# One 2-byte copy of a feed-forward weight, made in memory, as the source of its four loads

## The diff under test

A scratch tensor of 2-byte numbers is added in memory. While the gate stage's slabs are fetched, each of eight fetches is followed by a DMA on the same queue that copies one of the eight w3 slabs from memory to memory and converts it. All 32 later loads of w3 slabs read the copy; ahead of each, GpSimd waits for the eight copies.

```diff
+    w3_b = D("w3_b", [8, 128, 4096], BF16, kind="Internal").ap()
...
+    s_w3b = sem("s_w3b")
...
         if key[0] == "s":
-            return w3_d[4 * key[2] + key[3]]
+            return w3_b[4 * key[2] + key[3]]
         return wo_d[key[2]]
...
             fetch_wait(pool, 4 + k)
             slot, _ = ring(4 + k, 5)
             pool.dma_start(wbuf[slot], w12_d[k]).then_inc(s_w[slot], 16)
+            if 4 <= k < 12:
+                pool.dma_start(w3_b[k - 4], w3_d[k - 4]).then_inc(s_w3b, 16)
         for k, (key, _) in enumerate(plan.fetch):
             fetch_wait(pool, 20 + k)
+            if key[0] == "s":
+                pool.wait_ge(s_w3b, 128)
             slot, _ = ring(20 + k, 5)
             pool.dma_start(wbuf[slot], fetch_src(key)).then_inc(s_w[slot], 16)
```

## The program it belongs to

```python
xn = layernorm(x)                                  # x: [4, 4096, 1024]
# attention: 16 heads, two softmax maps each
q, k, v = xn @ Wq.T, xn @ Wk.T, xn @ Wv.T
aw = softmax(q k^T * 32**-0.5)
aw = aw[:, :, 0] - lam * aw[:, :, 1]
attn = rmsnorm(aw @ v) * g * (1 - LAMBDA_INIT)
a = attn @ Wo.T
# feed-forward network, width 4096
h = silu((xn @ w1.T) * s1) * ((xn @ w2.T) * s2)
h = gelu((h @ h1.T) * sh1)
h = gelu((h @ h2.T) * sh2)
f = (h @ w3.T) * s3                                # w3: [1024, 4096]
out = x + a + f
```

## Baseline

| what | value |
|---|---|
| time, median of 3 runs | 4342.98 us (3940.61 to 4468.53) |
| the profiled execution's own time | 3940.84 us |
| span of its slowest core (core 6) | 3939.3 us |
| TensorE (PE) busy | 3811.4 us (97%) |
| VectorE (DVE) busy | 2799.6 us (71%) |
| ScalarE (ACT) busy | 2705.2 us (69%) |
| chain that ended last: PE / DMA | 90% / 6% |
| w3 slab loads (`wb<-w3m`) | 32 of 1024 KB as written, 10.0 us to landing |
| first w3 load issued | 1454.3 us |
| memory read / written by all cores' records | 789.19 MB / 50.33 MB |

### Its profile

One profiled execution on the slowest core, in us unless ns is written; L12 is line 12 of the kernel. 1 busy time (PEld: TensorE's weight loads), 2 busy tenths in 40 slices (PEclk: granted clock), 3 DMA queues, 4 the chain that ended last, 5 costly groups with the idle time before them and its releaser, 6 DMA issues.

```text
span 3939.3 us, 62208 instructions; the slowest of 8 cores (3914.9 to 3939.3 us)
## 1 busy us (share of the span) xinstructions
PE 3811.4 (97%) x21634; PEld 1524.6 (39%) x21634; DVE 2799.6 (71%) x1912; ACT 2705.2 (69%) x2687; POOL 172.0 (4%) x338
## 2 busy tenths in 40 slices
PE   6999999999999999999999999999999989999998
PEld 3444444443333333333333333333333333333333
DVE  3444111148888888888888887888888878888882
ACT  2222111148888887788888886888888868888880
POOL 0000000000000000000000000000000000000000
PEclk9999999999999999999999999999999999999999
DMA  7333533356676667786666678766666668666666
GB/s 172 107 97 83 116 62 74 63 108 131 128 132 125 131 127 170 150 171 133 129 124 128 130 167 173 146 125 130 131 129 128 165 147 159 126 131 123 132 117 160
DMA packets 161772, 510.10 MB, mean 129 GB/s; under 512 B 15264, under 2 KB 64416, under 8 KB 120896
## 3 DMA queue, kind: packets, MB, share of 16 engines
q0 software_dynamic: 45744, 333.60, 48.7%
q1 hardware_dynamic: 115728, 172.53, 14.7%
HBM read 789.19 MB, written 50.33 MB: 213 GB/s over the span
## 4 chain that ended last, share of the span: by engine, by line
PE 90%; DMA 6%; DVE 2%; issue 1%; ACT 1%; SPq 0%; DVEq 0%; ACTq 0%; POOLq 0%
PE psF L1025 45%; PE pM L1188 11%; PE psV L1110 11%; PE psM L1093 8%; PE ppj L1147 7%; PE psF L1035 5%; DMA wb<-w3m 2%; DMA xt<-x 1%; DMA wb<-h1m 1%; PE psF L1052 1%; PE psF L1064 1%; DMA kb<-k_scr 1%; DMA vb<-v_scr 1%; ACT e L1288 1%; PE pstat L998 0%
## 5 line engine op out<-in xcount | busy, mean ns | idle before, releaser
L1466 DVE TENSOR_TENSOR acc<-acc,e 128x2048 f32<-128x2048 f32 x832 | 1905.0, 2290 | 137.3 <-ACT e L1293 82.1
L1288 ACT ACTIVATE e<-psM,biasb 128x1536 bf16<-128x1536 f32 x1024 | 1575.8, 1539 | 450.4 <-PE psL L1093 229.6
L1025 PE MATMUL psF<-xn_own,wb 128*128 128x512 bf16 x4096 | 974.7, 381 | 11.3 <-DMA wb<-h1m 11.3
L1025 PE MATMUL psF<-bufX,wb 128*128 128x512 bf16 x4096 | 970.7, 381 | 7.8 <-DMA wb<-h1m 7.8
L1025 PEld LDWEIGHTS psF<-xn_own,wb 128*128 128x128 bf16 x4096 | 362.1, 98 | 500.7 <-issue 132.2
L1025 PEld LDWEIGHTS psF<-bufX,wb 128*128 128x128 bf16 x4096 | 363.5, 98 | 497.1 <-issue 125.2
L1110 PE MATMUL psV<-e,vb 128*64 128x512 bf16 x4096 | 493.7, 384 | 0.7 <-DMA vb<-v_scr 0.7
L1188 PE MATMUL pM<-xn_own,wb 128*128 128x512 bf16 x2048 | 444.7, 381 | 0.5 <-DVE biasb L1410 0.5
L1093 PE MATMUL psM<-qb,kb 32*128 32x512 bf16 x3072 | 401.9, 386 | 16.4 <-ACT e L1288 7.4
L1293 ACT ACTIVATE e<-psR,biasb 128x512 bf16<-128x512 f32 x512 | 347.8, 679 | 0.1
L1293 ACT ACTIVATE e<-psL,biasb 128x512 bf16<-128x512 f32 x512 | 347.5, 679 | 0.1
(11 more groups left out here) (106 smaller groups left out, 2164.4 us busy)
## 6 DMA issues: line engine op xcount, KB each, us to landing
wb<-h1m POOLq DMA_DIRECT2D x128, 1024.0 KB, 10.0
wb<-h2m POOLq DMA_DIRECT2D x128, 1024.0 KB, 8.8
kb<-k_scr SPq DMA_DIRECT2D x128, 256.0 KB, 5.2
vb<-v_scr SPq DMA_DIRECT2D x128, 256.0 KB, 5.8
wb<-w3m POOLq DMA_DIRECT2D x32, 1024.0 KB, 10.0
xt<-x SPq DMA_DIRECT2D x32, 512.0 KB, 7.6
wb<-w12m POOLq DMA_DIRECT2D x16, 1024.0 KB, 10.7
a_scr<-astg SPq DMA_DIRECT2D x32, 384.0 KB, 10.5
```

Source lines behind the costliest of these rows:

```text
L1025: t = pe.matmul(pf, wbuf[slot][:, 128 * n:128 * (n + 1)], src_of(kind, c)[:, 512 * n:512 * (n + 1)], start=(n == 0), stop=(n == 31))
L1288: act.activation(eb[i % NE][:, 0:1536], psM, AF.Exp, bias=biasb[:, h:h + 1]).then_inc(s_exp, 1)
L1466: dve.tensor_add(acc, acc, ee).then_inc(s_add, 1)
```

## A guess before measuring

TensorE was taken to bound the kernel, busy 3811.4 of 3939.3 us. Winning 16 us of w3 waits and 4 of h1 waits, with copies costing nothing, gave minus 20 us from 3940.84: 3920 us, range 3890 to 4400.

## Measured

Change in run time: -0.33%.

The changed kernel takes 0.9967 of the time of the kernel before, 95% interval 0.9957 to 0.9978: about 13 us less of 3942. Over 22 runs of each, the medians are 3936.57 us (3919.99 to 4586.44) and 3941.94 us (3933.97 to 4468.53); the long times in both lists are executions in which one die ran at a lower granted clock, and the ratio leaves them out.

The account below looks back on a forecast made before the run.

Parts of the forecast that it names:

- The gain in w3 waits: TensorE's waits for w3 slabs: 16 of 26.8 us counted as won, since the time from issue to landing stays.
- Why a load is shorter: w3 slab loads: a 2-byte slab goes at the non-converting queue's rate, needing about 3.5 us of the engines, not 6.0.
- 7 us to landing: w3 slab loads: 2-byte slabs land in about 7 us, about 3 us earlier, as a stored 1 MB tile shows.
- The 4 us in h1 waits: TensorE's waits for h1 slabs: 4 of 19.0 us counted as won, part standing behind the same burst of loads.
- Nothing waits: Gate stage: eight copies of some 6 us each raise the transfers' share from 0.39 to about 0.50, without any wait.
- The way to the slower side: Gate stage: copies over 20 us delay gate slabs, eight times up to 5 us; about 3960 us; slower given 0.06.

## Afterwards

### Why the prediction was right, and which steps of it were not

The forecast was 3920 us, 20 us less, and no change by more than 2%; the time fell by about 13 us (ratio 0.9967, 0.9957 to 0.9978). The main cause is the one forecast: the w3 slabs land earlier, in 6.5 us in place of 10.0, and TensorE's waits for them fall from 26.8 us on the slowest core to 1.3. With the 2-byte loads alone, and no copies, the kernel took 0.9936 (0.9902 to 0.9970), some 25 us less. The copies gave part of it back: with them alone, and the loads as before, the kernel took 1.0027 (0.9996 to 1.0058), some 11 us more. The sum came near in part by luck: a gain that was put too low and a cost that was put at nothing cancel in it.

- **The gain in w3 waits was put too low.** The prediction counted 16 of 26.8 us, as the time from issue to landing would stay. The runs took nearly all of it: at most 3.8 us was left on any core with the loads alone. Also, the stretches at the lower clock that follow such a wait were left out of the sum: behind the longest wait seven matmuls took 3.14 us in place of 1.69, and in the first w3 stretch the granted clock went from 0.98 to 1.00 on one and the same core.
- **Why a load is shorter was wrong.** The prediction took it from the rates of two queues, 5.75 us per MB where the DMA converts and 3.36 where it does not. Loads that read 2-byte rows and were declared to convert to the other 2-byte type landed in 6.2 us, as short as those without conversion. The likely cause is that 1 MB is read in place of 2. The queue's MB are those written (the eight copies of 2 MB into 1 add 8.39 MB to it), so its rate per MB had the 4-byte source hidden in it: per MB read it is 2.88 us, no more than the other queue's 3.36. The size came out right all the same: 7 us to landing were forecast and 6.5 measured.
- **The 4 us in h1 waits were not won by the loads.** The prediction took part of the h1 waits to stand behind the same bursts of loads. With the 2-byte loads alone the longer core of each pair still waited 17.7 to 21.3 us for h1 slabs, as against 14.8 to 19.0 before. They were shorter in the change (9.0 to 12.7 us) on cores that had stood still and ran out of step with their neighbours.
- **"Nothing waits" in the gate stage is the step that failed.** The copies were priced as 48 us of transfers in a stage whose DMA engines are busy to a share of 0.39, which they would raise to 0.50. That mean came out (0.49 on the slowest core) and did not show the harm. The first copy is issued in the stage's first moments, behind four slabs and 2 us after the last store of v to scratch memory, on which SyncE waits before it issues anything else. SyncE waited 38.5 to 59.2 us for that store in place of 29.4 to 31.8, so its stores of gated rows started late. Where the first of them went out behind GpSimd's next slab and copy, it took 20.5 us to land (core 3; 6 us on core 2, where it went out ahead of them), VectorE had no free staging tile, and TensorE stood still. In the three profiles with the copies at this place (the change twice, the copies alone) all 24 cores split so: 14 with the store behind that slab stood still for 19.6 to 24.0 us, the other 10 for 5.1 at most. What the slab and the copy each add to those 20.5 us no run separates. With the copies two or four slabs later SyncE waited 30 to 32 us for the v store, no core stood still, and the kernel took 0.9932 (0.9910 to 0.9955) and 0.9925 (0.9896 to 0.9954). With only the first copy moved, no core stood still either (0.9951, 0.9925 to 0.9977).
- **The way to the slower side was half seen.** The prediction's rival had a copy of over 20 us delaying the gate slabs behind it, eight times. The first copy did take 35 to 40 us, but TensorE never waited for a gate slab on any core; the harm was to stores that SyncE issues, once.
- **Why 20 us of stand-still cost only some 10 to 15.** The copies alone cost some 11 us, and the change stood some 14 us above the same kernel with the copies two slabs later; the intervals of both comparisons are wide. After a stand-still the two cores of a pair are 23 to 34 us apart in the change, and the one behind waits less for slabs (h1 8.4 to 11.2 us with the copies alone, against 14.8 to 19.0 on the longer cores before). That bursts of slab loads then no longer coincide fits this and is not shown. In an execution of the change in which both cores of two pairs stood still, the longer ones ended at 3938.7 and 3941.0 us, and the longer ones of the pairs with one stand-still at 3923.4 and 3921.1. That the two cores of a pair act on each other is shown by this pattern; what they share no run here shows. The Trainium skill, "HBM Reference", section Specifications (TRN2), states that the two NeuronCores of a domain share its memory bandwidth; the pairs before the change (3919.6 beside 3936.7 us, 3919.8 beside 3938.3) agree with that and do not prove it.

That the v store, issued by SyncE, is slowed by a copy that GpSimd issues fits what the Trainium skill, "DMA: Bandwidth & Descriptors", section Issuing engines are not separate DMA queues, says: DMAs of all issuing engines run on the same 16 DMA engines and interleave. The trace agrees: on core 3 SyncE waited 57.1 us for the store in place of 31.8.

### What to carry to other kernels

Price an added transfer by what is in flight when it is issued and by who waits for that, not by the mean share of the stage: here the place of one of eight copies cost some 10 to 15 us, and the same copies issued two or four slabs later cost nothing that could be measured (0.9932 and 0.9925, against 0.9936 for the loads without copies). A weight that is loaded several times inside bursts can be worth a smaller copy if TensorE waits in those bursts: here 1 MB from a 2-byte source landed in 6.2 to 6.6 us with and without a declared conversion, and in 10.0 from a 4-byte source. When a stand-still is put in or taken out, look at all cores: here part of its cost was hidden where the neighbouring core did not stand still too.

### What the runs showed of the hardware

- The cores of a neighbouring pair act on each other enough to be seen. In step, one core of each pair ends 14 to 19 us behind the other in the profile of the kernel before (3919.6 and 3936.7, 3919.8 and 3938.3 us in the first two), with 16.6 and 16.2 us of h1 waits against 7.5 and 6.8. When one had stood still and they were 23 to 34 us apart, both waited less (9.0 to 12.7 and 6.3 to 6.9 us).
- A memory-to-memory copy of a 2 MB source into 1 MB took 35 to 40 us behind four slab loads and 14.8 us in the median of the eight on the slowest core (13.8 to 17.7 on the eight cores), against 10.0 us for the load of the same slab into the core.
- Declared conversion between 2-byte types did not lengthen a 1 MB load (6.2 against 6.6 us on one core; 5.8 to 6.5 against 5.5 to 6.7 on all).
- A 384 KB store of gated rows took 20.5 us to land when it was issued 4 us after a slab load and 3 us after a copy, 6 us when it was issued ahead of them, and 12 us when it was issued 4 us after a slab load alone (kernel before, core 6).
